# A retrieval layer with 64 experts a token: the choice of a tile gets a clock of its own

## The diff under test

Each tile c has a clock k = n - begin(c), and its choice is placed by k alone. From the third tile on, begin(c) moves one half head ahead per tile until it is three earlier; with begin(c) = 16(c - 2) + 4 the clock would agree with the old start. For the tiles from 5 on, k = j - 1 in the tile two ahead of c. In half heads of the running tile, for these tiles:

| piece (of the tile ahead or two ahead) | before | after |
|---|---|---|
| last score product of quarters 0, 1, 2, 3 (TensorE) | 1, 3, 9, 12 | 15, 1, 8, 10 |
| VectorE's wait for the scores of quarters 0, 1, 2, 3 | 4, 6, 11, 14 | 1, 3, 9, 11 |
| places of quarter 3 | 0 | 13 |
| indices of the first half | 9 | 6 |
| weights | 15 | 12 |
| indices of the second half | 1 of the tile itself | 12 of the tile ahead |

The operations, their number and their sizes stay the same. The diff, cut (the old `step` bodies are the ones printed above):

```diff
+    AHEAD = 3
+
+    def begin(c):
+        return (c - 2) * HALVES + 4 - (AHEAD - max(0, AHEAD - max(0, c - 2)))
+
+    def choosing(n):
+        return [(c, n - begin(c)) for c in range(max(1, n // HALVES), min(NT, n // HALVES + 4))]
+
     def run(step):
-        for t in range(NT):
-            step(t, t % 2, t // 2, min(3, NT - 1 - t), t == 0)
+        for n in range(NT * HALVES):
+            step(n, *divmod(n, HALVES))
...
         @block.vector
+            def choice(c, k):
+                par = c % 2
+                if k == -8 and c > 2:
+                    norm(c, par, c // 2)
+                if k == 0:
+                    top_values(0)
+                if k == 2:
+                    top_values(1)
+                if k == 4:
+                    top_places(0)
+                if k == 5:
+                    top_places(1)
+                if k == 7:
+                    pair_sums(0)
+                if k == 8:
+                    top_values(2)
+                if k == 9:
+                    pair_best(0)
+                if k == 10:
+                    top_values(3)
+                    top_places(2)
+                if k == 11:
+                    pair_places(0)
+                if k == 12:
+                    top_places(3)
...
+                if k == 21:
+                    indices(par, 0)
+                    mark_places()
...
+                if k == 27:
+                    indices(par, 1)
+                    weights(par)
+
+            def step(n, t, j):
+                par = t % 2
+                dve.wait_ge(row_in[n % GROUPS], (n // GROUPS + 1) * 64)
+                made_products = products(t, par, j)
...
+                for c, k in choosing(n):
+                    if k in (0, 2, 8, 10):
+                        dve.wait_ge(ev["scored"], c * NQ + (0, 2, 8, 10).index(k) + 1)
+                if j > 0:
+                    coefficients(t, par, j - 1)
+                elif t > 0:
+                    coefficients(t - 1, 1 - par, HALVES - 1)
+                for c, k in choosing(n):
+                    choice(c, k)
...
         @block.scalar
-                    if j in (1, 8, 10) and more >= 2:
-                        seed((1, 8, 10).index(j) + 1)
-                    if j == 15 and more >= 3:
-                        seed(0)
-                        turned(t + 3, 1 - par)
-                    if j == 7 and more >= 1:
+                for c, k in choosing(n):
+                    if k == -5 and c > 2:
+                        turned(c, c % 2)
+                    if k in (-4, -2, 5, 6) and (c > 2 or k > -4):
+                        seed((-4, -2, 5, 6).index(k))
+                    if k == 19:
                         exponents()
...
         @block.tensor
-                chunk_at = {0: 0, 2: 1, 8: 2, 11: 3}
+                score_at = {-3: 0, -1: 1, 6: 2, 8: 3}
+                for c, k in choosing(n):
+                    if k == -6 and c > 2:
+                        turn(c)
+                    for part in range(2):
+                        if k - part in score_at:
+                            score(c, c % 2, score_at[k - part], 2 * part)
+                            score(c, c % 2, score_at[k - part], 2 * part + 1)
```

More of the change, by code:

```diff
@@ L989, in finish @@
                 dve.tensor_tensor(x2, out_ps[:, par, :], x2, ALU.add).then_inc(ev["y_done"], 1)
[L991 to L1071, removed]
@@ new lines, in choice @@
+            def choice(c, k):
[23 more added lines that the diff above has]
+                    top_places(3)
+                if k == 13:
+                    split_places(0)
+                    pair_sums(1)
+                if k == 15:
+                    mark_places()
+                    pair_best(1)
+                if k == 17:
+                    keep_marked(0)
+                    pair_places(1)
+                    shift_best()
+                if k == 19:
+                    pick_marked()
+                    split_places(1)
+                if k == 21:
+                    indices(par, 0)
+                    mark_places()
+                if k == 22:
+                    exp_sum()
+                if k == 23:
+                    keep_marked(1)
+                if k == 24:
+                    exp_inverse()
+                if k == 25:
+                    pick_marked()
+                if k == 27:
+                    indices(par, 1)
+                    weights(par)
@@ new lines, in step @@
+            def step(n, t, j):
+                par = t % 2
+                dve.wait_ge(row_in[n % GROUPS], (n // GROUPS + 1) * 64)
+                made_products = products(t, par, j)
+                if n == 0:
+                    made_products.then_inc(ev["multiplied"], 1)
+                for c, k in choosing(n):
[7 more added lines that the diff above has]
+                    choice(c, k)
+                if j == 5 and t > 0:
+                    finish(t - 1, 1 - par, (t - 1) // 2)
+                if j == 8 and t + 1 < NT:
+                    norm_again(t + 1, 1 - par, (t + 1) // 2)
+                if j > 0:
+                    diagonals(t, j - 1)
+                elif t > 0:
+                    diagonals(t - 1, HALVES - 1)
@@ L1150, in sums_of_products, with step @@
                 ins.then_inc(ev["summed"], 1)
[L1152 to L1162, removed]
-                    if j in (1, 8, 10) and more >= 2:
-                        seed((1, 8, 10).index(j) + 1)
-                    if j == 15 and more >= 3:
-                        seed(0)
-                        turned(t + 3, 1 - par)
-                    if j == 7 and more >= 1:
+            def step(n, t, j):
+                if n == 0:
+                    act.wait_ge(ev["multiplied"], 1)
+                else:
+                    act.wait_ge(ev["coef_done"], n)
+                sums_of_products(t, j)
+                act.wait_ge(ev["summed"], n + 1)
+                act.activation(act_h[:, j % RING, :], hid[:, j % RING, :], ACT.Gelu_apprx_tanh)\
+                   .then_inc(ev["gelu_done"], 1)
+                for c, k in choosing(n):
[3 more added lines that the diff above has]
+                        seed((-4, -2, 5, 6).index(k))
+                    if k == 19:
                         exponents()
@@ L1313, in score, with step @@
                     mm.then_inc(ev["scored"], 1)
-            def step(t, par, half, more, first):
-                chunk_at = {0: 0, 2: 1, 8: 2, 11: 3}
[L1317 to L1334, removed]
+            def step(n, t, j):
+                score_at = {-3: 0, -1: 1, 6: 2, 8: 3}
[6 more added lines that the diff above has]
+                            score(c, c % 2, score_at[k - part], 2 * part + 1)
+                if j == 0:
+                    wait(pe, "y_done", t - 1)
+                pe.wait_ge(ev["diag_done"], n + 1)
+                for k in range(HALF):
+                    mm = pe.matmul(out_ps[:, t % 2, :], diag[:, j % RING, k, :],
+                                   four(n)[:, k, D:2 * D],
+                                   start=(j == 0 and k == 0),
+                                   stop=(j == HALVES - 1 and k == HALF - 1))
+                mm.then_inc(ev["up_done"], 1)
             queries_times_cov()
```

## The computation

```python
sim = jnp.einsum('pbnhd,hkpd->pbnhk', q, keys)
sx, ix = jax.lax.top_k(sim[0], TOPK)
sy, iy = jax.lax.top_k(sim[1], TOPK)
all_scores = (sx[..., :, None] + sy[..., None, :]).reshape(b, n, H, TOPK * TOPK)
all_indices = (ix[..., :, None] * NUM_KEYS + iy[..., None, :]).reshape(b, n, H, TOPK * TOPK)
scores, pk = jax.lax.top_k(all_scores, TOPK)
indices = jnp.take_along_axis(all_indices, pk, axis=-1)
wd = down_embed[indices]
wu = up_embed[indices]
h = gelu_new(jnp.einsum('bnd,bnhkd->bnhk', x, wd))
h = jax.nn.softmax(scores, axis=-1) * h
out = jnp.einsum('bnhk,bnhkd->bnd', h, wu)
```

## Where the time went without the edit

| | before |
|---|---|
| time, median of 3 runs (lowest to highest) | 3585.36 us (3582.44 to 3586.73) |
| profiled execution: its time / its span | 3580.46 us / 3578.4 us |
| granted TensorE clock, mean of the span | 0.918 of full speed |
| busy: PE / DVE / ACT / POOL | 83% / 67% / 51% / 60% |
| gathers (queue q0) | 1073.87 MB |
| DMA rate in slices 8 to 39 of 40, the steady part of the expert stage | 358 to 373 GB/s |

### Its profile

The page is one execution under the profiler, slowest core; times in us unless marked ns, Lnnn a source line. Parts: engine busy times, 40 slices in busy tenths (PEclk is TensorE's granted clock), DMA queues, the critical chain, the costliest instruction groups (busy, mean ns, idle before and its releaser), DMA issues.

```text
span 3578.4 us, 36087 instructions
## 1 busy us (share of the span) xinstructions
PE 2967.0 (83%) x10310; PEld 1436.7 (40%) x10310; DVE 2388.1 (67%) x5220; ACT 1815.7 (51%) x5589; POOL 2140.0 (60%) x2224
## 2 busy tenths in 40 slices
PE   8999996878778778887788788788778788888877
PEld 6777673333333333333333333333333333333333
DVE  6888354766767666766666667766667576666675
ACT  3555213555545545555555555555455455555554
POOL 2555304666666666666666666666666666666665
PEclk9999997989989989999899899999989898989988
DMA  6221006999999999999999999999999999999997
GB/s 221 72 72 64 16 29 256 361 367 362 359 365 365 364 359 373 365 358 360 365 364 369 368 359 364 362 360 362 362 362 365 361 366 364 361 363 370 361 361 308
DMA packets 324861, 1133.07 MB, mean 317 GB/s; under 512 B 36331, under 2 KB 36971, under 8 KB 324024
## 3 DMA queue, kind: packets, MB, share of 16 engines
q0 software_dynamic: 294912, 1073.87, 78.9%
q1 hardware_dynamic: 29088, 56.41, 4.4%
q10 hardware_dynamic: 664, 0.50, 0.1%
HBM read 1113.87 MB, written 16.78 MB: 316 GB/s over the span
## 4 chain that ended last, share of the span: by engine, by line
another core or an unknown queue 19%; DVE 18%; PE 17%; ACT 17%; issue 13%; POOL 1%; DMA 0%; POOLq 0%; DVEq 0%; ACTq 0%
PE banks L1330 12%; ACT rows L1149 11%; DVE rows L966 6%; DVE expert_diag L980 4%; PE banks L1309 3%; DVE expert_top_s L881 2%; ACT expert_more_rows L1149 2%; DVE expert_top_i L889 1%; POOL rows L785 1%; ACT expert_act_h L1161 1%; PE banks L1244 1%; DVE expert_coef L972 1%; DVE expert_best_i L912 1%; ACT L1161 1%
## 5 line engine op out<-in xcount | busy, mean ns | idle before, releaser
L785 POOL DMA_INDIRECT rows<-in_table,expert_idx x1824 | 1725.2, 946 | 991.5 <-issue 634.0
L1330 PE MATMUL banks<-rows,expert_diag 128*128 128x512 f32 x3648 | 1803.5, 646 | 503.3 <-DVE expert_diag L980 228.2
L1149 ACT ACTIVATE rows<-rows 128x512 f32<-128x512 f32 x1824 | 1123.6, 617 | 731.9 <-DVE expert_coef L972 382.6
L1330 PEld LDWEIGHTS banks<-rows,expert_diag 128*128 128x128 f32 x3648 | 741.0, 207 | 1516.1 <-issue 1045.3
L966 DVE TENSOR_TENSOR rows<-rows,banks 128x2048 f32<-128x2048 f32 x456 | 1037.3, 2275 | 11.0 <-issue 6.3
L972 DVE TENSOR_TENSOR expert_coef<-expert_act_h,expert_prob 128x4 f32<-128x4 f32 x512 | 80.6, 157 | 812.8 <-remote 398.9
L1309 PE MATMUL banks<-amat,expert_xnT 128*128 128x512 f32 x992 | 467.1, 595 | 2.7 <-ACT banks L1140 1.8
L980 DVE TENSOR_TENSOR expert_diag<-banks,expert_coef 128x512 f32<-128x512 f32 x512 | 346.8, 677 | 38.2 <-remote 18.9
L1149 ACT ACTIVATION_READ_ACCUMULATOR rows<-rows 128x1 f32 x1824 | 340.5, 187 | 0.1
L1161 ACT ACTIVATE expert_act_h<-expert_hid 128x4 f32<-128x4 f32 x512 | 105.1, 205 | 380.0 <-remote 318.6
L1309 PEld LDWEIGHTS banks<-amat,expert_xnT 128*128 128x128 f32 x992 | 189.0, 191 | 241.5 <-issue 236.5
(11 more groups left out here) (125 smaller groups left out, 2061.8 us busy)
## 6 DMA issues: line engine op xcount, KB each, us to landing
rows<-in_table,expert_idx POOLq DMA_INDIRECT x1824
attention_xT_t<-in_x_T SPq DMA_DIRECT2D x32, 256.0 KB, 3.0
attention_x_t<-in_x SPq DMA_DIRECT2D x32, 256.0 KB, 3.1
x_dram<-rows SPq DMA_DIRECT2D x32, 256.0 KB, 2.0
expert_x_t<-x_dram SPq DMA_DIRECT2D x32, 256.0 KB
out_y<-expert_x_t SPq DMA_DIRECT2D x32, 256.0 KB
rows<-in_w_q SPq DMA_DIRECT2D x4, 1024.0 KB, 6.2
rows<-in_w_qT SPq DMA_DIRECT2D x4, 1024.0 KB, 8.8
```

Source lines behind the costliest of these rows:

```text
L785: pool.indirect_dma_start(four(n)[:, k, :], None, table[:, :], bass.IndirectOffsetOnAxis(ap=idx[:, t % 2, at:at + 1], axis=0))\
L1149: ins = act.activation(down, down, ACT.Copy, accum_out=hid[:, j % RING, k:k + 1])
L1330: mm = pe.matmul(out_ps[:, par, :], diag[:, j % RING, k, :], four(t * HALVES + j)[:, k, D:2 * D], start=(j == 0 and k == 0), stop=(j == HA ...
```

## Forecast, written ahead of the run

The expert stage's loop of gathers, VectorE products and TensorE sums freeing groups was taken to pace the kernel, not transfers. 3585 us plus 30 us for score waits less 5 us for indices gave 3610 us, range 3535 to 3680 us.

## Timing with the edit

New time over old: 1.039, so slower.

The changed kernel takes 3723.1 us (median of 8 runs, 3719.7 to 3740.0) against 3585.7 us for the kernel before, timed beside it. The ratio is 1.039, with an interval of 1.0373 to 1.0406: 137 us slower. The profiled execution has a span of 3731.1 us at a mean granted clock of 0.894 (before 3578.4 us and 0.918).

What follows compares the result with a forecast made beforehand.

Steps and rivals of the forecast that it cites:

- Indices earlier: Expert stage: writing a tile's gather indices sooner gains almost nothing, 0 to 10 us, as the gather waited for a freed group.
- The distance as the cost: VectorE's score waits: fewer half heads after TensorE's last product, 2, 2, 1, 1 for 3, 3, 2, 2; 30 us stays.
- 3.2 us short, twice in a tile: Waits with a distance of one: TensorE needs 3.60 plus 1.88 us against VectorE's 2.27 us; 190 us over 30 tiles.
- the row of before on which it rested: Old kernel's timeline: VectorE stood from 2074.5 to 2082.8 us at half head 14, put down to its wait for scores.
- The ring and the waits that exist already should absorb most; a sixth stays: Expert stage: the nine-half-head gather ring and existing waits hide most of the 190 us shortfall, leaving 30 us.
- the 5 us for the indices: Expert stage: gain credited to earlier indices, subtracted from the 30 us loss at the score waits.
- The way to the other side: Late indices in unread tiles: sooner gathers give back 2 us a tile, ending at 3525 us; faster by over 0.2%: 0.32.

## Looking back

### Why the prediction missed: right cause, a fifth of the size

The prediction was 3610 us, in a range of 3535 to 3680 us, with a chance of 0.50 that the kernel gets slower at all; measured were 3723.1 us. The forecast was a loss of 25 us; it came to 137 us.

**The main cause of the outcome.** In the changed kernel TensorE's last score product of quarters 2 and 3 comes one half head before VectorE waits for it; before, it came two. With the score products of these two quarters alone put one half head earlier, the changed kernel was within 0.4% of the old one (ratio 1.0031, 1.0019 to 1.0044, against 1.039), and with all four earlier there was no difference left (1.0004). At these two waits VectorE stood 13.0 and 9.1 us per tile in the changed kernel, 4.7 and 5.3 us before, and 5.4 and 4.3 us with the two put back. As it makes the diagonals that TensorE adds up with only after the wait, TensorE ran dry behind it (12.35 us at one such place), came back at half clock (6.73 us for a half head in place of 3.60), and the groups of row buffers came free late, so that the gathers lost rate: 346 GB/s from 1500 to 2000 us, where it was 363.

**Indices earlier: worth almost nothing. Right.** The indices were already 3 to 20 us ahead of their first gather and are now 24 to 34 us ahead, and the time without the late scores is that of the old kernel. No gather that was read had waited for them.

**The distance as the cost. Right.** Starting the choice three half heads sooner was harmless: with that taken back and the rest of the change kept, the kernel was still 3.6% slower.

**"3.2 us short, twice in a tile." Too small.** It was worked out from one half head (3.60 us) and two score products (1.88 us) that TensorE still has to do while VectorE has products of 2.27 us. In the trace after, over tiles 5 to 28, TensorE's record of the last score product ends 6.2 us (quarter 2) and 6.7 us (quarter 3) after VectorE began to wait. The half head was one, as in the sum; but two more score products stand ahead of it (1.7 us from start to start), and TensorE began them only 1.3 us (quarter 2) and 1.8 us (quarter 3) after the half head's diagonals were done. And VectorE went on only 7.3 us (quarter 2) and 2.9 us (quarter 3) after that record, which the sum did not have at all, though the row of before on which it rested had shown just that: the product recorded through at 2076.7 us, VectorE on at 2082.8. Against the kernel before, these two waits grew by 13.1 us a tile (tiles 5 to 28): 9.5 us of it lie ahead of the end of TensorE's record and 3.5 us behind it.

**"The ring and the waits that exist already should absorb most; a sixth stays." This is the step that failed, together with the size of the sum above it.** It was a guess at 30 us that no row carried. The tile grew by 5.1 us, for 12.1 us more of VectorE's idle time at the waits for quarters 2 and 3, 3.7 us more at quarter 0 and 2.3 us less at quarter 1: 13.5 us in all, of which 38% stayed in the end, and not a sixth, of a sum twice the 6.4 us that I had. Neither error alone takes the forecast out of its range: 38% of 6.4 us over 30 tiles makes 3653 us, a sixth of 13.5 us makes 3648 us, and only both together make 3734 us (the 5 us for the indices taken off each time). My reading of why so much stays, which no run tested: the nine groups cover a transfer that comes late, but no group is released while VectorE and TensorE stand together. GpSimd issues what is free and stops, as it did for 5.09 us (2143.9 to 2149.0 us in the trace after) at the end of such a pause, when the release of a half head recorded as added up at 2136.9 us came at 2148.2 us.

**The way to the other side** (gathers that begin sooner give back 2 us a tile) did not happen: the sooner indices released no gather.

What is not settled: with all score products one half head later and nothing else changed the kernel before took 1.3% longer (with those of quarters 2 and 3 alone 1.6%), and with quarter 2 also moved up to quarter 3 it took 2.5% longer; the other 1.4 points up to the changed kernel's 3.9% come by elimination from the rest of VectorE's new order together with the late scores (without them that order costs nothing: 1.0004); which piece it is was not tried.

The Trainium skill has, in "TensorE: Matmul & The Clock Gate", section "What's actually happening", that an idle array falls back to 1.2 GHz and runs at 2.4 GHz when busy. The trace after agrees: the granted clock was 1.00 while TensorE worked without a gap, and 0.50, that is 1.2 GHz of 2.4, in the stretches at the end of its pause of 12.35 us and behind it.

### What to carry to other kernels

When a schedule is shifted as a whole, write down for every handover between two engines how many steps lie between producer and consumer, before and after: shifting all of it was free here, and one step less at two handovers cost 3.6% in the new order and 1.6% in the old one. A wait is dear where the waiting engine feeds the one that it waits for, since both then stop; no buffer between them helps then, by my reading of the trace. Ask of data that is made earlier whether anything waited for it: an index 11 us ahead of its gather gains nothing at 28 us.

### What the runs showed of the hardware

VectorE's release by the scores often came long after the record of the TensorE product that gives it. Of the 48 waits for quarters 2 and 3 in tiles 5 to 28 of the changed kernel, 24 ended at once (0.0 us) with the later of that record and the begin of the wait, and 24 only 8.2 to 14.6 us after it, none between. In the 3 us before the wait ended, the transfers that finished come to 294 to 373 GB/s in the first kind and to 397 to 421 GB/s in the second (counted packets of 3.64 KB). So in this kernel it was late only where the transfers had just run at full rate. (In the kernel before the two kinds are less clean: some waits of 9 us ended when the rate had already dropped to 217 or 257 GB/s.) Several engines went on within a microsecond of one another: in the pause in which TensorE stood for 12.35 us, VectorE went on at 2148.2 us and GpSimd at 2149.0 us, 4 to 5 us after GpSimd had issued its last gather.

Two things in the trace speak for a signal that is held back, and against a TensorE that ends later than its record. In 19 of the 24 late waits TensorE's signal for the half head that it had added up just before the scores came 0.06 us ahead of the signal for the scores (2148.16 and 2148.22 us in that pause), though the records of the two end 1.72 us apart. And in all 24 the granted clock had been down at 0.50 for 3.6 to 12.0 us before VectorE went on (since 2143.4 us in that pause), where it was 1.00 while TensorE worked without a gap (2132 to 2138 us). What holds the signal back stays open. Of the 13.1 us by which the waits for quarters 2 and 3 grew, such delay makes 3.5 us; how much of the loss in time goes back to it, no run shows.
